# Delta-rule layer on eight cores: the unit diagonal by a maximum, half-precision parts of the solver matrix, an own stage order for each engine

## The edit

- The matrix `mi` was made on GpSimd as `m * strict + ident` for each chunk (two operations of 128x512). Now VectorE makes it with one maximum of `m` and a table that holds 1 on the diagonal and -3e38 elsewhere.
- ScalarE rounds `mi` to half precision (`high`), GpSimd subtracts that from `mi` (`low`), and the residual (`solve1`) is the sum of two half-precision products. `w0`, the other factor, is half precision too. `mi` itself now lies in the buffer of `dec`.
- The merges of levels 1 and 2 read `mi_high` where they read a third mask product (`mneg[2]`); the sign is put in where `yl` is written. GpSimd's `mask` stage has one level left.
- In the first merge TensorE no longer adds the old value of chunk 1 by an identity matmul, with ScalarE copying the sum; VectorE adds it, as it does for chunk 0.
- The copy `r16[0]` is a stage of its own (`right`) that reads `v`; the transposes of group 1 (`kv`) go to the banks X, Y, Z.
- Each engine has its own stage table in both layers, with new orders; the number of `busy` and `warm` matmuls is the same. The order of the weight loads of layer 2 is changed as well.

```diff
-PACK32 = (("ident", (P,)), ("after", (P,)), ("upto", (P,)), ("strict", (P,)), ("dt_bias", (HV,)), ("A_log", (HV,)),
+PACK32 = (("ident", (P,)), ("after", (P,)), ("upto", (P,)), ("floor", (P,)), ("dt_bias", (HV,)), ("A_log", (HV,)),
           ("norm_weight", (1,)), ("conv_w", (GRP, 2 * KG + HG, 4)))
-PACK16 = (("ident16", (P,)), ("never16", (HG, P)), ("masks16", (3, P)), ("unit16", (2 * HG, BLK)),
+PACK16 = (("ident16", (P,)), ("never16", (HG, P)), ("masks16", (2, P)), ("unit16", (2 * HG, BLK)),
           ("block16", (P // BLK, BLK)))
 
...
     c = {"ident": np.eye(P, dtype=np.float32), "after": (i > t).astype(np.float32), "upto": (i <= t).astype(np.float32),
-         "strict": up.astype(np.float32), "ident16": np.eye(P, dtype=np.float16)}
+         "floor": np.where(i == t, np.float32(1.0), np.float32(-3e38)), "ident16": np.eye(P, dtype=np.float16)}
     c["never16"] = np.tile(np.where(i > t, np.float16(-30000), np.float16(0))[:, None, :], (1, HG, 1))
     masks = [up & (i // 16 == t // 16)]
     for n in (32, 64, 128):
         masks.append(up & (i // n == t // n) & (i // (n // 2) != t // (n // 2)))
-    masks = masks[:2] + [masks[2] | masks[3]]
+    masks = masks[:2]
...
 
-LAYER_1 = """
-gate.0.0 pj.0.0.0 pj.0.0.1 pj.0.1.0 gate.0.1 tap.0.0 gate.0.2 conv.0.0.1 gate.0.3 gate.0.4 conv.0.0.2 split.2
-conv.0.0.3 pj.0.1.1 conv.0.1.1 conv.0.1.2 tap.0.1 pj.0.2.0 split.3 split.4 split.5 tap.0.2 conv.0.1.3 busy.0.0
...
+LAYER_1 = {
+    "tensor": """
+gate.0.0 pj.0.0.0 pj.0.0.1 pj.0.1.0 pj.0.1.1 gate.0.3 pj.0.2.0 pj.0.2.1 pj.0.3.0 pj.0.3.1 pj.0.4.0 pj.0.4.1 pj.0.5.0
+pj.0.5.1 pj.0.6.0 pj.0.6.1 pj.0.7.0 pj.0.7.1 kv.0 decay.0.0 pj.1.0.0 pj.1.0.1 pj.1.1.0 pj.1.1.1 ssq.0 decay.0.1 kht.0
+busy.0.0 busy.0.1 busy.0.2 busy.0.3 kk.0 busy.0.4 pj.1.2.0 pj.1.2.1 pj.1.3.0 busy.0.5 jac.0.0 jac.0.1 jac.0.2 pj.1.3.1
+jac.0.3 pj.1.4.0 busy.0.6 jac.0.4 pj.1.4.1 jac.0.5 busy.0.7 busy.0.8 busy.0.9 busy.0.10 jac.0.6 busy.0.11 busy.0.12
+busy.0.13 jac.0.7 busy.0.14 busy.0.15 jac.0.8 pj.1.5.0 jac.0.9 pj.1.5.1 jac.0.10 pj.1.6.0 jac.0.11 pj.1.6.1 jac.0.12
+busy.0.16 jac.0.13 busy.0.17 pj.1.7.0 jac.0.14 busy.0.18 busy.0.19 kv.1 turn.0 pj.1.7.1 lev_y.0.0 z.0.0 lev_t.0.0
+z.0.1 lev_y.0.1 lev_t.0.1 z.0.2 lev_y.0.2 lev_t.0.2 solve0.0.0 ssq.1 solve1.0.0 decay.1.0 solve2.0.0 kht.1 decay.1.1
+state.0.0 kk.1 state.0.1 ksqs.0 z.0.3 pj.2.0.0 pj.2.0.1 jac.1.0 pj.2.1.0 jac.1.1 solve0.0.1 solve1.0.1 pj.2.1.1
...
+    "scalar": """
+gate.0.0 gate.0.1 tap.0.0 gate.0.4 split.2 tap.0.1 split.3 silu.0.0 split.4 tap.0.2 split.5 split.6 tap.0.3 tap.0.4
+split.7 tap.0.5 silu.0.1 split.8 split.9 tap.0.6 silu.0.2 tap.0.7 kv.0 silu_q.0 squares.0 decay.0.0 tap.1.0 tap.1.1
...
+    "vector": """
+gate.0.0 gate.0.1 gate.0.2 conv.0.0.1 conv.0.0.2 conv.0.0.3 conv.0.1.1 conv.0.1.2 conv.0.1.3 pre.0 conv.0.2.1
+conv.0.2.2 conv.0.2.3 conv.0.3.1 conv.0.3.2 conv.0.3.3 gate.0.4 conv.0.4.1 conv.0.4.2 conv.0.4.3 conv.0.5.1 conv.0.5.2
...
+    "gpsimd": """
+split.2 split.3 split.4 split.5 split.6 split.7 split.8 pre.0 split.9 squares.0 krs.0 decay.0.0 decay.0.1 split.10
+split.11 split.12 split.13 split.14 mask.0.1 kdec.0 split.15 pre.1 split.16 split.17 split.18 split.19 squares.1 low.0
...
-        mi, at = two("mi", [P, 2, HG, P]), two("at", [P, 2, HG, P])
+        mi, at = dec, two("at", [P, 2, HG, P])
+        mi_high, mi_low = (two(f"mi_{part}", [P, 2, HG, P], F16) for part in ("high", "low"))
         decb = at
-        mneg = [sb(f"mneg{n}", [P, 2, HG, P], F16) for n in range(3)]
+        mneg = [sb(f"mneg{n}", [P, 2, HG, P], F16) for n in range(2)]
         tc = sb("tc", [P, 2 * HG, BLK], F16)
...
+        w0, w, st = sb("w0", [P, HG, P], F16), sb("w", [P, HG, P]), sb("st", [P, HG, P])
         tk, tq = sb("tk", [P, HG, P]), sb("tq", [P, HG, P])
...
 
-        def run(eng, fns):
-            for name, g, *args in program:
+        def run(engine, fns):
+            for name, g, *args in programs[engine]:
                 if name in fns:
                     fns[name](*((g, g % 2) if name not in ONCE else (g,) if name == "split" else ()), *args)
 
...
                 def kv(f, q):
+                    keys, *values = (X, Y, Z) if f == 1 else (FA, FB, FC)
+                    if f == 0:
+                        pe.wait_ge(a_pre, 6)
                     pe.wait_ge(a_silu, f * 4 + 1)
                     for c in range(2):
                         for h in range(KG):
-                            ins = pe.transpose(FA[:, (c * KG + h) * P:(c * KG + h + 1) * P],
+                            ins = pe.transpose(keys[:, (c * KG + h) * P:(c * KG + h + 1) * P],
                                                yk[:, h, c * P:(c + 1) * P], ident)
...
-                    pe.wait_ge(g_mask, f * 4 + (2, 4, 4)[l])
...
+                        pe.wait_ge(g_mask, f * 2 + 2)
                         pe.wait_ge(d_tt, f + 1)
                         pe.wait_ge(d_a, f * 2 + 2)
                         pe.wait_ge(d_tb, f * 2 + 2)
                     if l == 1:
-                        for s, n in ((d_T, 2 * f + 1), (a_T, f + 1), (d_TT, 3 * f + 1), (a_TT, 3 * f + 1)):
+                        pe.wait_ge(a_mh, f * 2 + 2)
+                        for s, n in ((d_T, 3 * f + 2), (d_TT, 4 * f + 2)):
...
-                                ins = pe.matmul(bk[b, h * w:(h + 1) * w], mneg[2][a, c, h, b], tf[a, c, h, a],
+                                ins = pe.matmul(bk[b, h * w:(h + 1) * w], mi_high[q][a, c, h, b], tf[a, c, h, a],
                                                 start=True, stop=True)
                         ins.then_inc(p_y, 1)
...
                     if l == 0:
                         for c in range(2):
                             pe.wait_ge((d_y, a_y)[c], f * 3 + 1)
-                            bk = (FC, FB)[c]
-                            if c:
-                                pe.matmul(bk, ident16, tf[:, c].rearrange("p h t -> p (h t)"),
-                                          start=True, stop=True, skip_group_check=True)
                             for h in range(HG):
-                                ins = pe.matmul(bk[:, h * P:(h + 1) * P], tt[q][:, c, h, :], yl[:, c, h, :],
-                                                start=(c == 0), stop=True, skip_group_check=(c > 0))
+                                ins = pe.matmul((FC, FB)[c][:, h * P:(h + 1) * P], tt[q][:, c, h, :], yl[:, c, h, :],
+                                                start=True, stop=True)
                             ins.then_inc(p_T, 1)
                             if c == 1:
-                                pe.wait_ge(d_T, f * 2 + 1)
-                            bk = (FA, FC)[c]
-                            if c:
-                                pe.matmul(bk, ident16, tt[q][:, c].rearrange("p h t -> p (h t)"),
-                                          start=True, stop=True, skip_group_check=True)
+                                pe.wait_ge(d_T, f * 3 + 1)
                             for h in range(HG):
-                                ins = pe.matmul(bk[:, h * P:(h + 1) * P], yl[:, c, h, :], tt[q][:, c, h, :],
-                                                start=(c == 0), stop=True, skip_group_check=(c > 0))
+                                ins = pe.matmul((FA, FC)[c][:, h * P:(h + 1) * P], yl[:, c, h, :], tt[q][:, c, h, :],
+                                                start=True, stop=True)
                             ins.then_inc(p_TT, 1)
                     if l == 1:
...
                 def solve1(i, q, c):
                     pe.wait_ge(a_w0, i * 2 + c + 1)
-                    pe.wait_ge(g_mi, i * 4 + c + 3)
+                    pe.wait_ge(g_lo, i * 2 + c + 1)
                     if c == 0:
                         wait(pe, d_x, i * 2 - 1)
                     else:
                         pe.wait_ge(d_tk, i + 1)
-                    heads_mm((Y, Z)[c], mi[q][:, c], w0, p_res)
+                    bk = (Y, Z)[c]
+                    for h in range(HG):
+                        for part in (mi_high, mi_low):
+                            ins = pe.matmul(bk[:, h * P:(h + 1) * P], part[q][:, c, h, :], w0[:, h, :],
+                                            start=part is mi_high, stop=part is mi_low)
+                    ins.then_inc(p_res, 1)
 
...
-                    act.activation(flat(kraw), FA, ACT.Copy).then_inc(a_k, 1)
+                    keys, *values = (X, Y, Z) if f == 1 else (FA, FB, FC)
+                    act.activation(flat(kraw), keys, ACT.Copy).then_inc(a_k, 1)
                     for c in range(2):
                         act.wait_ge(p_v, f * 2 + c + 1)
-                        act.activation(flat(v[q][:, c]), (FB, FC)[c], ACT.Copy).then_inc(a_v, 1)
-                        if c == 0:
-                            act.activation(flat(r16[0]), FB, ACT.Copy).then_inc(a_r16, 1)
+                        act.activation(flat(v[q][:, c]), values[c], ACT.Copy).then_inc(a_v, 1)
+
+                def right(f, q):
+                    act.wait_ge(a_v, f * 2 + 1)
```

(93 more changed lines are left out.)

166 lines of the change are left out of this document (96 added, 70 removed).

## What the kernel has to compute

```python
x = layernorm(x + delta_rule_attention(x))       # x: 8 x 256 x 512, "layer 1"
x = layernorm(x + cross_attention(x, ctx_512))   # "layer 2"
x = layernorm(x + ternary_ffn(x))

# layer 1: 8 key heads, 16 value heads, 128 wide, causal conv of width 4, silu
S = S * exp(gt)
v_adj = (vt - einsum('bhk,bhkv->bhv', kt, S)) * bt
S = S + kt[..., None] * v_adj[..., None, :]
o = einsum('bhk,bhkv->bhv', qt, S)               # for each of 256 positions
o = o * rsqrt(mean(o * o) + 1e-6) * norm_weight * silu(z)
return o @ W_out
```

## Where the time went without the edit

| what | value |
|---|---|
| time, median of 3 runs | 399.37 us (399.1 to 399.39) |
| span of the profiled execution, slowest core (core 5) | 397.3 us |
| spans of the eight cores | 393.7 to 397.3 us |
| TensorE busy | 369.1 us, 93% |
| VectorE busy | 239.3 us, 60% |
| ScalarE busy | 233.6 us, 59% |
| GpSimd busy | 249.1 us, 63% |
| mean granted TensorE clock, core 5 | 0.976 |

### One profiled run, no edit

How to read it: one execution, slowest core, us unless ns; L and a number is a source line. 1 busy time by engine, 2 the same in 40 slices (tenths; PEclk the granted TensorE clock), 3 DMA queues, 4 the chain that set the end, 5 groups by cost and what they waited for, 6 DMA issues and landing times. The chain is left out here.

```text
span 397.3 us, 7805 instructions; the slowest of 8 cores (393.7 to 397.3 us)
## 1 busy us (share of the span) xinstructions
PE 369.1 (93%) x3017; PEld 294.5 (74%) x3017; DVE 239.3 (60%) x477; ACT 233.6 (59%) x496; POOL 249.1 (63%) x215
## 2 busy tenths in 40 slices
PE   6799888999999999999999988799999999998993
PEld 3788777899679977896569547678887887656881
DVE  1566895298775778555542355657855668454534
ACT  2669357844758435765335422768767757657750
POOL 0277789768897989769414712787956957231432
PEclk9589999999999999999999999899999999999998
DMA  7999040720033000042009709995999396500001
GB/s 156 323 302 277 25 158 2 200 107 2 0 102 114 2 2 2 0 135 81 0 2 270 233 4 217 332 241 162 148 267 268 86 250 138 157 13 1 2 0 53
DMA packets 11701, 48.04 MB, mean 121 GB/s; under 512 B 1296, under 2 KB 1808, under 8 KB 9872
## 3 DMA queue, kind: packets, MB, share of 16 engines
q1 hardware_dynamic: 11664, 47.54, 42.7%
HBM read 47.01 MB, written 0.52 MB: 120 GB/s over the span
## 5 line engine op out<-in xcount | busy, mean ns | idle before, releaser
L1221 POOL TENSOR_TENSOR w_low<-wp,w_high 128x512 fp32r<-128x512 f32 x31 | 40.1, 1309 | 23.8 <-ACT w_high L892 23.6
L574 PE MATMUL bank<-xh,w_high 128*128 128x256 f32 x192 | 43.5, 323 | 4.3 <-ACT w_high L892 3.4
L1721 POOL TENSOR_TENSOR rot<-rot 128x1024 f32<-128x1024 f32 (+1 forms) x16 | 29.3, 1840 | 28.5 <-DVE rot L1636 28.5
L574 PE MATMUL bank<-xl,w_high 128*128 128x256 f32 x192 | 37.1, 289 | 0.0
L574 PE MATMUL bank<-xh,w_low 128*128 128x256 f32 x192 | 37.0, 289 | 0.0
L574 PEld LDWEIGHTS bank<-xh,w_high 128*128 128x128 f32 x192 | 29.9, 200 | 5.8 <-issue 3.9
L817 PE MATMUL bank<-wo,at 128*128 128x512 f32 x64 | 33.9, 622 | 0.0
L1221 POOL TENSOR_TENSOR w_low<-wz,w_high 128x512 fp32r<-128x512 f32 x16 | 20.4, 1279 | 18.7 <-ACT w_high L892 18.7
L574 PEld LDWEIGHTS bank<-xl,w_high 128*128 128x128 f32 x192 | 29.9, 198 | 0.0
L574 PEld LDWEIGHTS bank<-xh,w_low 128*128 128x128 f32 x192 | 29.8, 198 | 0.0
L1634 DVE TENSOR_TENSOR rot<-bank,cosq 128x512 f32<-128x512 f32 x24 | 16.5, 686 | 17.3 <-PE bank L1459 15.7
(11 more groups left out here) (292 smaller groups left out, 1106.2 us busy)
## 6 DMA issues: line engine op xcount, KB each, us to landing
wp<-in_W_qkv SPq DMA_DIRECT2D x8, 512.0 KB, 12.6
wp<-in_W_qkv SPq DMA_DIRECT2D x4, 1024.0 KB, 13.3
wz<-in_W_z SPq DMA_DIRECT2D x4, 1024.0 KB, 8.6
wo<-in_W_out SPq DMA_DIRECT2D x4, 1024.0 KB, 8.6
wkq<-in_w_kc_q SPq DMA_DIRECT2D x4, 768.0 KB, 11.7
wkv<-in_WgT SPq DMA_DIRECT2D x6, 512.0 KB, 9.8
wp<-in_WqT SPq DMA_DIRECT2D x6, 512.0 KB, 9.6
wkv<-in_WuT SPq DMA_DIRECT2D x5, 512.0 KB, 8.5
```

The lines of the kernel that those rows point to most:

```text
L574: ins = pe.matmul(bank, w[:, k, :], x[:, k, :], start=(k == 0 and part == 0), stop=(k == DC - 1 and part == 2))
L1221: pool.tensor_tensor(wl[n % RING], raw_tile(n), wh[n % RING].bitcast(F32), ALU.subtract).then_inc(g_wl, 1)
L1721: pool.tensor_tensor(rot[:, tiles], rot[:, tiles], rot2[:, tiles], ALU.add).then_inc(g_rope, 1)
```

## Measured

Change in run time: +0.57%.

The changed kernel took 401.20 us (median of 13 runs, 399.47 to 404.52), the kernel before in the same comparison 399.18 us (398.63 to 400.2). The ratio is 1.0057, 95% interval 1.0032 to 1.0081: slower by about half a per cent. Some later comparisons hold a few executions of 416 to 445 us, in which two or more cores show a lower granted clock; they count in the medians, which they move by at most 0.3 us, and not in the ratios. In the profiled execution the slowest core took 398.6 us; the others lie between 392.1 and 397.9 us.

The account below looks back on a forecast made before the run. The prediction took TensorE to set the end, busy 157.01 of 160 us from 60 to 220 us. Its sum was 399.4 - 5.6 + 1.0 - 1.5 = 393.3 us, range 388.5 to 399.5 us.

Parts of the forecast that it names:

- the credit of 1.5 us for the new orders: Both layers: separate engine orders recover TensorE idle time, 3 us at 60-220 us and 3.95 us at 240-260 us; 1.5 us credited.
- The terms on TensorE: Layer 1: identity matmuls and the residual's float32 products leave TensorE, together saving 5.6 us.
- The eight identity matmuls: First merge, layer 1: matmuls carrying the old value leave TensorE, saving 1.5 and 1.6 us.
- The residual's products: Layer 1 solver: float32 products, 8.7 us busy, become 64 half-precision products at 6.2 us, returning 2.5 us.
- almost one for one: From 60 to 220 us: work leaving TensorE shortens the stretch nearly fully, if other engines create no waits; 5.6 us leaves.
- the charge of 1 us: Layer 1's last group: VectorE's longer first merge, which other matmuls cannot fill there, adds 1 us.
- forecast: 11: VectorE, layer 1: eight maxima and eight more merge additions, about 0.69 us each, add 11 us of work.
- strongest way to slower: Blocked order: TensorE stands at VectorE's sums, second layer waits for data; over 8 us, giving 402 us; slower 0.15.

## Afterwards

### Why the prediction was wrong

**The outcome.** Forecast were 393.3 us, in a range of 388.5 to 399.5, with a chance of 0.80 for faster. Measured were 401.20 us against 399.18 us, a ratio of 1.0057 (1.0032 to 1.0081).

**The main cause.** The change made layer 1 shorter and lost more than that in layer 2, by layer 2's new stage orders and load list. The new layer 1 with layer 2's old orders and loads took 396.87 us against 399.91 us for the kernel before; the full change took 401.20 us against 399.18 us. Layer 2's new orders and loads so cost some 4.3 us by the medians, and 5.1 us with each kernel taken against the one before of its own comparison.

The mechanism is a short step on TensorE's path that is late because something for a later use, which waits for memory, went first. It shows in several places, of which the latest one decides. The rope of layer 2 is a product with two tables on VectorE, added up on GpSimd, which TensorE's next product (C.0) needs. In the profiled execution of the changed kernel it was the load: the rope tables were issued behind the query weights, the second landed 6.9 to 10.0 us after its issue (before 5.0 to 6.2), and TensorE waited up to 2.2 us for VectorE's rope products, which it didn't before. On GpSimd, which runs its stages in order, the split of the query weights now stood ahead of the rope's additions, but was done before the products were there. With the rope tables loaded first again, that split became the late one, and the kernel got no faster (403.53 us). With layer 2's old loads and orders, moving this split ahead of the additions, and nothing else, raised 396.87 to 400.67 us: on the core looked at, VectorE's products were ready at 240.5 us, GpSimd began to add them at 246.07 us, and TensorE waited 5.4 us, where it had waited 2.5. ScalarE's new start of layer 2 alone (the rounding of the query weights ahead of a conversion that frees the buffer of a later load, and the conversion of that load ahead of the copy of C.0's result) raised it to 400.78 us, with 3.5 us of wait for that copy. The Trainium skill says so of the queues ("PSUM — Partial Sum Buffer", Engine vs sequencer instructions): those of ScalarE, VectorE and GpSimd are strict first in, first out; the finished rope products that lay behind the split for 5.5 us agree.

Not separated are the stage orders of layer 2 and its list of loads as wholes: every run with all the new orders had the new list too, but for its first entries, and those with the old list had at most the start of one engine's new order.

**The step that failed** was the credit of 1.5 us for the new orders. It took the idle time of TensorE as something that orders can only recover, and reasoned that layer 2 has no work removed, so nothing much could happen there. No work was added there either, and it lost 4.3 to 5.1 us. The changed tables had the two signs: the rope tables issued behind the query weights, and `split_q.2` as GpSimd's first stage ahead of `rope.0.1`. The profile before showed what they would meet: VectorE's first rope product already waited 1.55 us for the rope table, and DMA was busy 0.95 of the time from 240 to 260 us. Loading the query weights ahead of the two rope tables, put into the kernel before by itself, cost 2.1 us (402.00 us against 399.91). Against the kernel before, the sum had -6.1 us and +2.0 were measured; of the 8.1 us between them some 5.1 are layer 2's loss, 1.5 the credit, and 1.6 the shortfall of layer 1 (3.0 where the sum had 4.6, below).

**The terms on TensorE came out near their sum.** Its busy time fell by 6.0 us (369.1 to 363.1), where 5.6 were forecast. The eight identity matmuls went as forecast (3.1 us). The residual's products were mis-sized: they fell from 8.74 to 4.92 us, 3.8 us where 2.5 were forecast. The estimate took half-precision products at 97 ns each; alternating in pairs they come to 77 ns (4.92 us / 64). The two together are 6.9 us; the slowest core after also stood 5.6 us longer at 1.2 GHz, by the mean clocks and spans (0.969 of 398.6 us against 0.976 of 397.3 us), which lengthens other products, and no run separates this.

**That what leaves TensorE shortens the kernel "almost one for one" did not hold.** Of those 6 us the end saw 3.0, with layer 2 as it was, where the sum had 4.6 for them with the charge of 1 us. TensorE's waits from the first transpose to the end of layer 1 rose from 3.8 to 8.1 us, 5.4 of them for VectorE. It was busy 98% of the middle of layer 1 before; without those 6 us it meets the chain through VectorE's sums, on which the change put 10.6 us more work by its groups (forecast: 11). That VectorE's added work makes these waits is read from the traces; no run takes it away. With the new operations under the old orders of both layers and the old banks for `kv` the kernel took 412.34 us, with 13.2 us of waits; so the gain needs more than the new operations, but how much of that 412.34 us is due to where the new stages were put in that run isn't known.

**The clock is part of the price, not a cause of its own.** Before, the stretch between the query projections A.1 and A.2 took 12.3 or 12.4 us on cores at 2.4 GHz throughout and 13.9 us on those with 3.4 us at 1.2 GHz, with the same waits, so one such fall costs 1.5 to 1.6 us. After, all eight cores fall there, five of them for 6.8 us, and those take 15.9 to 17.3 us. On the slowest core TensorE had stood idle for 2.2 us at 243 to 245 us, ahead of the fall at 247.3 us; idling alone doesn't settle it, for a core of the kernel before idled 2.5 us there and kept 2.4 GHz. The Trainium skill ("TensorE: Matmul & The Clock Gate", HAM oscillation — how this bites in real kernels) describes such falls after waits for data; the traces agree in part, as the falls come behind waits of 2.1 to 2.7 us, but not behind each of them. Another fall of 3.4 us, near 69 us in layer 1, shows after the change on five of eight cores and on none before; cores with it took 43.9 to 44.3 us from the first group's transpose to the second's, those without it 43.0 or 43.1 us.

**The time is that of the slowest core, and the new orders of layer 2 spread the cores.** Over the runs the cores of the changed kernel range from 389.9 to 402.7 us, with the median at 396.9; the fastest are below any of the kernel before (392.8 to 398.8 us). With layer 2's old orders and loads they range from 391.0 to 395.5 us, with the median at 392.3. Undoing the late places one after another helped the median core in the end, and the slowest hardly. With the rope tables first the kernel took 403.53 us (median core 397.3). With GpSimd's split back as well it took 402.25 us (median core 395.5); in the profiled execution four cores ended at 390.9 to 392.3 us and one at 400.3. With ScalarE's start back too it took 401.17 us (median core 395.2); there ScalarE of the last core waited 5.1 us for key weights near 280 us, and TensorE 4.7 us behind it. Which later places cost how much was left open.

**What the forecast had right.** Its strongest way to slower, at 402 us, named TensorE standing at VectorE's sums and layer 2 waiting for data. Both showed, but the first didn't make layer 1 longer, so that the number came out near is in part luck. It was given a chance of 0.15, for want of a look at which stage stands ahead of which on GpSimd and ScalarE.

### What to carry to other kernels

An order of stages for an in-order engine should be read for one thing before any sum: does a stage that waits for a load stand ahead of a short step that the bound engine needs? Such a place costs nothing while the load is in time, as GpSimd's split in the changed kernel, and some 4 us, with the fall of the clock, when it is late, as the same split with the tables loaded first; and of eight cores, whose landing times differ, the latest one sets the time. So mending the place that a trace shows can bring out the next one: after each mend look again. When work is taken off a saturated engine, don't count all of it at the end: here half came through, as the waits for the engines beside it rose. And judge a change of two layers by exchanging one layer at a time: here that turned a loss of 0.6% into a gain of 0.8%.

### What the runs showed of the hardware

Two half-precision products in place of one float32 product of 128x128x128 took 77 ns each against 273 ns for the float32 one (8.74 us / 32), so the pair costs 56% of it. The same 384 KB load (`sinq`) took 5.0 to 6.2 us from issue to landing as the second of its burst, over the eight cores of one execution, and 6.9 to 10.0 us as the third, behind 512 KB. And the same load of key weights in one execution reached ScalarE 5.1 us late on one core and 0.5 us late on another.
